# Attention over images: another prologue, other PSUM banks for the first projections, and a last store in parts

### What is the reference?

```python
B, C, H, W = (32, 256, 32, 32)            # 1024 tokens an image
h = _group_norm(x, norm_w, norm_b)        # 8 groups of 32 channels
qkv = jnp.einsum('bchw,oc->bohw', h, qkv_w) + qkv_b
q, k, v = jnp.split(qkv, 3, axis=1)
attn = jax.nn.softmax(jnp.einsum('bqc,bck->bqk', q, k) * C ** (-0.5), axis=-1)
h = jnp.einsum('bqk,bkc->bqc', attn, v)
return x + jnp.einsum('bchw,oc->bohw', h, proj_w) + proj_b
```

### What does the change do?

- The norm weights are no longer loaded 128 times over: one row is loaded, a matmul with ones spreads it into PSUM and ScalarE copies it out. GpSimd's products `wqs` and `wvs` are gone; the norm weight on the other side of the products is applied to the rows of the results (`cols[:, 8:]`, `fcols`).
- The first image is normalised by VectorE in three spans of tokens; ScalarE makes `n_hi` from x itself. The product W2 stands ahead of the one that spreads M's largest entry, and W2's scaling comes after the first scores.
- The `t` pieces of image 0 and the first two of image 1 go to the value banks `ps_o`. The group statistics, normalisation and high parts of the next image move one slot earlier in every image; the output bias two slots later.
- In the last image, the final column block is made in two halves of 256 queries, the stores are cut into five, and the store of the image before waits until the last transposes are issued.

```diff
-    GROUP_AT = 2
-    NORMALISE_AT = 3
-    HIGH_AT = {3: 0, 4: 1}
+    GROUP_AT = 1
+    NORMALISE_AT = 2
+    HIGH_AT = {2: 0, 3: 1}
...
-    will_make("t", 0, 0, 0, bank=False)
-    will_make("t", 0, 1, 0, bank=False)
+    for m in range(CK):
+        will_make("t", 0, m, 0, bank=False)
     for g in range(SLOTS):
         b, i = divmod(g, QT)
         if i in T_AT and b + T_AT[i][0] < B:
-            will_make("t", b + T_AT[i][0], T_AT[i][1], T_AT[i][2])
+            will_make("t", b + T_AT[i][0], T_AT[i][1], T_AT[i][2], bank=(b > 0))
...
+            if b == 0 or (b, h) == (1, 0):
+                return slice(h * HALF, (h + 1) * HALF), ps_o[m][:, :]
             return slice(h * HALF, (h + 1) * HALF), bank_of("t", b, m, h)[:, :]
...
+        SPANS = (slice(0, P), slice(P, HALF), slice(HALF, N))
...
+        LAST_PARTS = [(c, 0, HALF) for c in range(CK)] + [(c, HALF, N) for c in range(CK - 1)]
+        LAST_PARTS += [(CK - 1, HALF, HALF + HALF // 2), (CK - 1, HALF + HALF // 2, N)]
...
-                H, k = divmod(g - LAG - 4, 4)
-                if k == 0 and 0 <= H < HALVES - 1 and H % 2 == 1:
-                    sp.wait_ge(res_ready, CK * (H + 1))
-                    sp.dma_start(out_v[H // 2], ximg[:, (H // 2) % XRING, :, :]).then_inc(stored[(H // 2) % XRING], 16)
+                for of in ((g,) if g < SLOTS - 1 else (g - 1, g) if g == SLOTS else ()):
+                    H, k = divmod(of - LAG - 4, 4)
+                    if k == 0 and 0 <= H < HALVES - 1 and H % 2 == 1:
+                        sp.wait_ge(res_ready, CK * (H + 1))
+                        sp.dma_start(out_v[H // 2], ximg[:, (H // 2) % XRING, :, :]).then_inc(stored[(H // 2) % XRING], 16)
...
+            for n, (c, lo, hi) in enumerate(LAST_PARTS):
+                sp.wait_ge(res_ready, CK * (HALVES - 2) + n + 1)
+                sp.dma_start(out_v[B - 1][:, c, lo:hi], ximg[:, r, c, lo:hi]).then_inc(stored[r], 16)
...
-            pool.wait_ge(wqk_loaded, 16)
-            pool.wait_ge(norm_loaded, 16)
-            nw_all = nwb[:, 0, :].unsqueeze(1).broadcast_to([P, CK, C])
-            G.tensor_tensor(wqs[:, :, :], wqk[:, 0:CK, :], nw_all, ALU.mult).then_inc(wqs_ready, 1)
...
-            at = slice(HALF, N)
-            pool.wait_ge(rstd_ready, 1)
-            for c in range(CK):
-                G.tensor_scalar(norm32[:, c, at], ximg[:, 0, c, at], wide_t[:, 0, 2 * c:2 * c + 1], rstd[:, c:c + 1],
-                                ALU.subtract, ALU.mult).then_inc(norm0[c][1], 1)
-            pool.wait_ge(wv_loaded, 16)
-            G.tensor_tensor(wvs[:, :, :], wv[:, :, :], nw_all, ALU.mult).then_inc(wvs_ready, 1)
-            c = CK - 1
-            pool.wait_ge(nhi0[c][1], 1)
-            G.tensor_tensor(n_lo[:, 0, c, at], norm32[:, c, at], n_hi[:, 0, c, at], ALU.subtract).then_inc(nlo0[c][1], 1)
-
-            add_bias(0)
...
+                if b == 1:
+                    add_bias(0)
...
+            def split_high0(s):
+                act.wait_ge(nbias_ready, 1)
+                for c in range(CK):
+                    last = nc.scalar.activation(n_hi[:, 0, c, SPANS[s]], ximg[:, 0, c, SPANS[s]], ACT.Identity,
+                                                bias=nbias[:, c:c + 1], scale=rstd[:, c:c + 1])
+                last.then_inc(nhi0[s], 1)
...
+            nc.scalar.dma_start(norm_row[:, :], norm_wb.rearrange("(a c) -> a c", a=1)).then_inc(norm_loaded, 16)
             nc.scalar.dma_start(cols[:, :], small).then_inc(small_loaded, 16)
-            nc.scalar.dma_start(nwb[:, :, :].rearrange("p s c -> p (s c)"),
-                                norm_wb.rearrange("(a c) -> a c", a=1).broadcast_to([P, 2 * C])).then_inc(norm_loaded, 16)
...
+            act.wait_ge(norm_spread, 1)
+            nc.scalar.activation(nwb[:, :, :].rearrange("p s c -> p (s c)"), ps_x[1][:, 0:2 * C], ACT.Copy).then_inc(nwb_ready, 1)
+            split_high0(0)
...
+                if (H, c) != (HALVES - 1, CK - 1):
+                    V.scalar_tensor_tensor(out=ximg[:, b % XRING, c, at], in0=ps_o[c][:, :], scalar=unscale[:, 1:2],
+                                           in1=ximg[:, b % XRING, c, at], op0=ALU.mult, op1=ALU.add).then_inc(res_ready, 1)
+                    return
+                for part, bank in enumerate((ps_o[c], ps_s[0])):
+                    dve.wait_ge(values_done, CK * H + c + 1 + part)
+                    _, lo, hi = LAST_PARTS[part - 2]
+                    V.scalar_tensor_tensor(out=ximg[:, b % XRING, c, lo:hi], in0=bank[:, 0:hi - lo], scalar=unscale[:, 1:2],
...
+            def row_maxima(n, rows):
+
+                step(V.tensor_reduce(rowmax[:, n, :], rows, AX.X, ALU.max, apply_absolute_value=True))
+                settle()
+                step(V.tensor_tensor(raw[:, n * (3 * CK + 1):n * (3 * CK + 1) + CK], rowmax[:, n, :], cols[:, 8:], ALU.mult))
...
+                V.tensor_scalar(fcols[:, n, :], cols[:, 8:], factor[:, n:n + 1], None, ALU.mult).then_inc(factor_ready, 1)
...
+            dve.wait_ge(m_done, 1)
+            row_maxima(0, ps_s[0][:, M_AT:T_COL].rearrange("p (k c) -> p k c", k=CK))
+            step(V.tensor_copy(raw[:, CK:2 * CK + 1], ps_s[0][:, T_COL:T_COL + CK + 1]))
+            step(V.tensor_copy(raw[:, 2 * CK + 1:3 * CK + 1], D_PLACE))
+            spread_largest(0, raw[:, 0:2 * CK])
             dve.wait_ge(rstd_ready, 1)
+            V.scalar_tensor_tensor(out=nbias[:, :], in0=wide_t[:, 0, 0:2 * CK:2], scalar=-1.0, in1=rstd[:, :], op0=ALU.mult,
+                                   op1=ALU.mult).then_inc(nbias_ready, 1)
             for c in range(CK):
+                step(normalise0(c, 0))
+            settle()
+            normal_low0(0)
             scale_from(0)
+            step(V.tensor_scalar(unscale[:, 0:1], quarter[:, 0:1], SCALE, None, ALU.mult))
+            V.tensor_scalar(tbias[:, :], raw[:, CK:2 * CK], factor[:, 0:1], 1.0 / VEC, ALU.mult, ALU.mult).then_inc(tbias_ready, 1)
             for c in range(CK):
+                step(normalise0(c, 1))
             for k in range(CK):
                 dve.wait_ge(mhi_ready, k + 1)
+                V.scalar_tensor_tensor(out=m_lo[:, k, :], in0=m_place(k), scalar=fcols[:, 0, k:k + 1], in1=m_hi[:, k, :],
                                        op0=ALU.mult, op1=ALU.subtract).then_inc(mlo_ready, 1)
             settle()
+            normal_low0(1)
+            step(normalise0(0, 2))
             dve.wait_ge(piece_hi, pieces["first",] + 1)
             for m in range(CK):
                 last = V.scalar_tensor_tensor(out=t_lo[:, 0, m, 0:P], in0=bank_of("first")[:, m * P:(m + 1) * P],
                                               scalar=tbias[:, m:m + 1], in1=t_hi[:, 0, m, 0:P], op0=ALU.add, op1=ALU.subtract)
             last.then_inc(piece_lo, 1)
+            step(normalise0(1, 2))
+            settle()
+            normal_low0(2)
+
+            dve.wait_ge(w2_done, 1)
+            row_maxima(1, w2_place)
+            dve.wait_ge(factor_ready, 1)
+            step(V.scalar_tensor_tensor(out=dvec[:, :], in0=raw[:, 2 * CK + 1:3 * CK + 1], scalar=1.0 / VEC, in1=fcols[:, 0, :],
+                                        op0=ALU.mult, op1=ALU.mult))
+            step(V.tensor_scalar(dconst[:, :], raw[:, 2 * CK:2 * CK + 1], factor[:, 0:1], 1.0 / (VEC * VEC), ALU.mult, ALU.mult))
+            spread_largest(1, raw[:, 3 * CK + 1:])
+            step(V.tensor_copy(w2_hi[:, :, C:VW], dvec[:, :].unsqueeze(2)))
             settle()
             step(V.tensor_tensor(w2_lo[:, :, C:VW], dvec[:, :].unsqueeze(2), w2_hi[:, :, C:VW], ALU.subtract))
+            maximum(0)
+            scale_from(1)
             step(V.tensor_scalar(unscale[:, 1:2], quarter[:, 1:2], 1.0 / PSCALE, None, ALU.mult))
+            for k in range(CK):
+                dve.wait_ge(w2hi_ready, k + 1)
+                last = V.scalar_tensor_tensor(out=w2_lo[:, k, 0:C], in0=w2_place[:, k, :], scalar=fcols[:, 1, k:k + 1],
+                                              in1=w2_hi[:, k, 0:C], op0=ALU.mult, op1=ALU.subtract)
+            last.then_inc(w2_ready, 1)
...
-                if g == 0:
-                    maximum(0)
...
-                if g == 2:
+                if g == 4:
...
             def t_piece(b, m, h):
-                if (b, h) != (0, 0):
+                if ("t", b, m, h) in use_no:
                     evacuated("t", b, m, h)
+                elif h == 1:
+                    pe.wait_ge(piece_lo, pieces["t", 0, m, 0] + 1)
+                elif b == 1:
+                    pe.wait_ge(piece_lo, pieces["t", 0, m, 1] + 1)
+                    pe.wait_ge(bout_ready, 1)
...
                 pe.wait_ge(piece_lo, pieces["v", b, 4 * part + 3] + 1)
-                for k in range(4 * part, 4 * part + 4):
+                tiles, bank, columns = range(4 * part, 4 * part + 4), ps_o[c], slice(0, HALF)
+                if (H, c) == (HALVES - 1, CK - 1):
+                    pe.wait_ge(piece_lo, pieces["v", b, QT - 1] + 1)
+                    pe.wait_ge(prob_ready, SLOTS)
```

(132 more changed lines are left out.)

32 lines of the change are left out of this document (3 added, 29 removed).

### What does the profiler show before the change?

How to read it: one execution, slowest core, us unless ns; L and a number is a source line. 1 busy time by engine, 2 the same in 40 slices (tenths; PEclk the granted TensorE clock), 3 DMA queues, 4 the chain that set the end, 5 groups by cost and what they waited for, 6 DMA issues and landing times.

```text
span 1705.4 us, 23219 instructions
## 1 busy us (share of the span) xinstructions
PE 1674.9 (98%) x8500; PEld 835.7 (49%) x8500; DVE 1280.0 (75%) x2800; ACT 858.2 (50%) x1225; POOL 266.9 (16%) x169
## 2 busy tenths in 40 slices
PE   5899999999999999999999999999999999999998
PEld 3344544544454444445455454445445444544544
DVE  6877777777777777777777777777777777777764
ACT  2555545555455554455554455554555554555542
POOL 2211011111011111011110111110111101111100
PEclk8999999999999999999999999999999999999999
DMA  2555565555565555555565655556555665555444
GB/s 90 114 106 133 129 128 118 123 106 131 128 136 104 109 129 130 130 127 113 101 136 124 136 108 119 117 126 135 128 109 105 130 130 130 113 124 110 104 107 112
DMA packets 559072, 204.19 MB, mean 120 GB/s; under 512 B 541936, under 2 KB 541936, under 8 KB 558960
## 3 DMA queue, kind: packets, MB, share of 16 engines
q1 hardware_dynamic: 558672, 202.45, 55.5%
q10 hardware_dynamic: 288, 0.27, 0.1%
HBM read 34.87 MB, written 33.55 MB: 40 GB/s over the span
## 4 chain that ended last, share of the span: by engine, by line
PE 96%; DVE 2%; DMA 1%; ACT 1%; POOL 0%; issue 0%; SPq 0%; DVEq 0%; ACTq 0%; POOLq 0%
PE ps_s L668 38%; PE ps_x L668 19%; PE ps_o L725 13%; PE ps_o L727 13%; PE ps_o L726 13%; DVE negmax L478 0%; DMA nwb<-in_norm_wb 0%; DMA pt_lo<-p_lo 0%; POOL norm L323 0%; PE ps_s L760 0%; DVE prob L520 0%; ACT prob L362 0%; DVE t_lo L461 0%; DVE p_lo L507 0%; DVE stats L430 0%
## 5 line engine op out<-in xcount | busy, mean ns | idle before, releaser
L370 ACT ACTIVATE p_hi<-prob,inverse 128x1024 f16<-128x1024 f32 x256 | 293.8, 1148 | 371.0 <-DVE inverse L502 371.0
L362 ACT ACTIVATE prob<-ps_s,shift,unscale 128x1024 f32<-128x1024 f32 x256 | 308.5, 1205 | 276.6 <-DVE shift L491 276.6
L478 DVE TENSOR_REDUCE negmax<-ps_s 128x1 f32<-128x1024 f32 x256 | 312.9, 1222 | 134.9 <-PE ps_s L668 133.7
L668 PE MATMUL ps_s<-n_hi,t_hi 128*128 128x512 f16 x1024 | 388.4, 379 | 2.3 <-ACT prob L362 0.9
L725 PE MATMUL ps_o<-pt_hi,v_hi 128*128 128x512 f16 x1024 | 388.1, 379 | 1.2 <-DMA pt_lo<-p_lo 1.2
L668 PE MATMUL ps_s<-n_lo,t_hi 128*128 128x512 f16 x1024 | 388.1, 379 | 0.0
L668 PE MATMUL ps_s<-n_hi,t_lo 128*128 128x512 f16 x1024 | 388.1, 379 | 0.0
L726 PE MATMUL ps_o<-pt_lo,v_hi 128*128 128x512 f16 x1024 | 388.1, 379 | 0.0
L727 PE MATMUL ps_o<-pt_hi,v_lo 128*128 128x512 f16 x1024 | 388.1, 379 | 0.0
L507 DVE SCALAR_TENSOR_TENSOR p_lo<-prob,inverse,p_hi 128x1024 f16<-128x1024 f32 x256 | 327.8, 1281 | 1.2 <-ACT p_hi L370 1.2
L291 POOL TENSOR_TENSOR rstd<-var,mhalf 128x2 f32<-128x2 f32 x32 | 22.2, 695 | 1039.6 <-DVE var L449 1039.6
(11 more groups left out here) (98 smaller groups left out, 1728.7 us busy)
## 6 DMA issues: line engine op xcount, KB each, us to landing
ximg<-in_x SPq DMA_DIRECT2D x31, 1024.0 KB, 5.5
out<-ximg SPq DMA_DIRECT2D x31, 1024.0 KB, 4.7
pt_hi<-p_hi SPq DMA_TRANSPOSE x256, 3.0
pt_lo<-p_lo SPq DMA_TRANSPOSE x256, 3.1
ximg<-in_x SPq DMA_DIRECT2D x2, 512.0 KB, 7.0
out<-ximg SPq DMA_DIRECT2D x2, 512.0 KB, 2.6
wqk<-in_qkv_w SPq DMA_DIRECT2D x1, 512.0 KB, 4.2
nwb<-in_norm_wb ACTq DMA_DIRECT2D x1, 256.0 KB, 6.0
```

The lines of the kernel that those rows point to most:

```text
L362: nc.scalar.activation(prob[:, j, :], ps_s[g % 2][:, :], ACT.Exp, bias=shift[:, j:j + 1], scale=unscale[:, 0:1], accum_out=rowsum[:, j:j + ...
L370: nc.scalar.activation(p_hi[:, j, :], prob[:, j, :], ACT.Copy, scale=inverse[:, j:j + 1]).then_inc(phi_ready, 1)
L478: V.tensor_reduce(negmax[:, g % GT:g % GT + 1], ps_s[g % 2][:, :], AX.X, ALU.max, negate=True).then_inc(max_ready, 1)
L668: last = T.matmul(dst, lhs(k), rhs(k), start=(n == 1), stop=(n == 3 * chunks))
```

### What were the times without the change?

| | before |
|---|---|
| median of three runs | 1707.46 us |
| the profiled execution's own time | 1707.2 us |
| its span in the trace | 1705.4 us |
| TensorE (PE) busy | 1674.9 us, 98% |
| VectorE (DVE) busy | 1280.0 us, 75% |
| ScalarE (ACT) busy | 858.2 us, 50% |
| GpSimd (POOL) busy | 266.9 us, 16% |
| chain that ended last, by engine | PE 96%, DVE 2%, DMA 1%, ACT 1% |
| stretch 0 to 28 us | PE 11.33, DVE 17.19, granted clock 0.82 |
| stretch 28 to 40 us | PE 11.19, DVE 9.80, clock 1.00 |
| stretch 40 to 52 us | PE 10.84, DVE 10.15, clock 1.00 |
| stretch 52 to 64 us | PE 6.90, DVE 8.97, clock 1.00 |
| stretch 76 to 128 us | PE 52.00, DVE 39.86, clock 1.00 |
| stretch 1690 to 1706 us | PE 10.52, DVE 2.02 |

### What was expected?

TensorE is busy throughout from 76 us, so time can be won only in its idle time before that and at the very end; 1 + 1 + 3.5 + 2 = 7.5 us, hence 1700.0 us, between 1696.0 and 1704.5.

### Did it help?

The edit hardly moved the run time (-0.2%).

The changed kernel takes 1703.68 us, the median of 21 executions; the kernel before takes 1707.14 us, the median of 21 as well. The ratio is 0.998, with a 95% interval of 0.9974 to 0.9987. So 3.5 us are gained where 7.5 were forecast.

The account below looks back on a forecast made before the run.

Parts of the forecast that it names:

- prologue: Before the first value piece: one-row norm load and GpSimd's products off the path start that piece at 29.5 to 30, about 1 us.
- first slots: From 28 to 76 us: 7.0 us of TensorE waits for banks and GpSimd go, part returns as VectorE waits; 3.5 us gained.
- early score maximum: Image 0, after the first value piece: the first score maximum, already taken, helps VectorE by another 1 us.
- The end: Last image: most of the 1.20 us transpose wait goes, last result halves from 0.75 us, smaller store; 2 us together.
- The strongest way to a slower time: Second slot of every image: VectorE half a microsecond late for a bank in 31 images, about 1715 us; slower: 0.06.

### Why was the prediction right in its direction and wrong in its size?

The main cause of the measured outcome: of the 3.5 us gained, about 2 come from the last image (that part alone, put on the kernel before, took it from 1706.94 to 1705.03 us, a ratio of 0.9987 with an interval of 0.9977 to 0.9996; the traces give 2.4), and only 1.1 to 1.6 from prologue and first slots, for which 5.5 were forecast. There the change wins about 4 us in its best executions: in one of 1700.69 us the span is 6.5 us shorter than before, of which 2.4 lie at the end. But most executions are 3 to 5 us longer, because TensorE runs slowly in two places: in the product W2 (3.65 us instead of 1.97) and behind the gap before the first value piece (granted clock 0.50). In one of 1705.32 us the two cost 4.6 us. With four idle gaps of TensorE filled by matmuls that nobody reads, the changed kernel took 1700.75 us instead of 1703.7, a ratio to before of 0.9958 instead of 0.998.

Two executions of the changed kernel were traced, one from each end. Against the trace of the kernel before, the short one gains 2.06 us up to the first value piece, 2.0 from there to the first product with the values, and 2.4 behind it. The long one gains nothing up to the first value piece (30.77 against 30.75 us), loses 0.5 in the first slots, and gains the same 2.4 behind them.

Point by point.

- **The prologue, forecast at 1 us by putting the first value piece at 29.5 to 30 us.** This step failed, in that it took one number for what has two. The piece started at 28.69 us in one execution and 30.77 in another, against 30.75 before. The forecast had expected the first scores some 5 us sooner, and they came 7.3 us sooner in the short execution (20.86 against 28.15). But the change runs the W2 product before the matmul that spreads M's largest entry, and this product took 1.97 us in the one and 3.65 in the other, so that M's scale came late. With the spreading matmul back in front, the kernel took 1702.27 us, a ratio of 0.9966 to before instead of 0.998, and its first value piece started at 28.74 us although the W2 product took 3.62.
- **The first slots, forecast at 3.5 us, with another 1 us from the early score maximum.** This is the step that failed most: 2.0 us in the best execution and a loss of 0.5 in a long one, where 4.5 were forecast. The waits for banks and for GpSimd's tokens (7.0 us) went, and part came back as waits for VectorE and ScalarE, as the forecast said: behind the first value piece TensorE waited 8.6 us before (2.8 + 2.3 + 1.9 + 0.9 + 0.7) and 5.7 after (2.8 + 1.8 + 1.1). So 2.9 us of waits are saved; what the early score maximum brought was not measured by itself. The failed step is that idle time was priced as idle time alone, with TensorE's clock put at nothing. Ahead of the first value piece TensorE now stands still for 3.5 us, because W2's scaling ends a long VectorE chain. The forecast had this gap: first scores some 5 us earlier, the first value piece not. It did not see that the clock can fall with it. In an execution of 1705.32 us the granted clock was 0.50, which is 1.2 GHz, from 30 to 36 us, 19 matmuls were done there instead of 31, and 2.5 us were lost. Filled at this gap and at one before the fifth scores, the kernel took 1702.01 us instead of 1703.94.
- **Where a fall of the clock costs and where not.** The half clock was already there in the prologue of before (granted clock 0.82 from 0 to 28 us), and its W2 product took 3.78 us. That product stood on the path: from its start at 21.72 us to the first value piece at 30.75 TensorE waited for only 0.74 us. In the changed kernel the fifth scores run at the same half clock without cost: with a filler there the sixth scores started at 54.82 us, without it at 54.86, as they wait for ScalarE's exponent. Behind the gap before the first value piece it does cost, as 12 matmuls of t pieces stand there for which ScalarE and VectorE wait.
- **A gap and the clock behind it.** The Trainium skill (TensorE: Matmul & The Clock Gate, section HAM oscillation — how this bites in real kernels) describes how waits between bursts of matmuls throttle the clock, so that each next burst starts slowly. One trace of the changed kernel agrees, with 3.45 us of idle time and 0.50 behind it; in another the gap of 3.46 us had 1.00 behind it. The same page of the Trainium skill says, in the section What's actually happening, that the number of slow matmuls at the start varies from one run of a kernel to the next. The 1.97 and 3.65 us of one and the same product agree with it.
- **The end, forecast at 2 us.** Right: 1.9 us by the part alone, and 2.4 by the traces.
- **The strongest way to a slower time**, a crowded second slot in all images, did not come: TensorE was busy for 52.00 of 52.00 us from 76 to 128 us, as before. Nor did the crowded slot help: with the statistics back in their old slots the kernel took 1704.04 us, the same.

Even in the best execution the terms miss in opposite directions: the prologue brings 1 us more than forecast, the first slots bring 2.5 us less. That their sum with the end, 6.5 us, lies so near the forecast of 7.5 is in part luck.

What stays open: in which share of executions each of the two losses falls. Two of them were profiled, and they are the two ends; the groups between, at 1702.6 to 1704.1 us, would fit one loss without the other, but no trace here shows one. Why the clock fell behind one gap of 3.45 us and not behind one of 3.46 is open too.

### What carries over to other kernels?

When a change moves work ahead and leaves TensorE idle for some microseconds in a place where matmuls then hold up others, price the matmuls behind the gap at half speed too, and give a range that holds both cases. Ask first whether anything waits for those matmuls: where the next ones wait for another engine anyway, the slow clock cost nothing here. Order matmuls so that a short one which others wait for does not stand behind a long one whose speed is uncertain. Read the single times of a kernel beside its page: a page is one execution, and here it was one of the three shortest of 31.

### What did the runs show of the hardware?

- The granted clock of a stretch does not tell all. Where the eight W2 matmuls took 3.65 us it was recorded as 1.00, as it was where they took 1.97; in the kernel before they took 3.78 at a recorded 0.50. So, before the first recorded fall of the clock, the duration of a known matmul was the better witness here.
- A gap's length alone did not tell whether the clock fell. Behind 3.46 us of idle time it was granted at 1.00 in one execution, behind 3.45 us at 0.50 in another of the same kernel, and behind 2.16 us, before the fifth scores, it fell in both.
- The recorded mean clock of the kernel before varied between 0.996 and 1.0 from one execution to the next, and does not sort their times: 1707.42 us came with 0.996, 1707.23 with 1.0, and both 1706.39 and 1708.34 with 0.997.
- A multiply with accumulation of 128x256 on VectorE took 1.48 us in the kernel before, while GpSimd's product of the weights ran beside it; the three behind it took 0.41 to 0.42, as all four did in the changed kernel, where GpSimd does no such product. That the one held up the other was not tried by itself.
